# Second FFN layer ordered by part, the last Gelu written twice from PSUM, and ScalarE's last round peeled

## What was changed

The second layer is drawn by part: matmuls that read the high part of h (`HIGH`, c 0 and 2) and those that read the low part (`LOW`, c 1) are items of their own, placed from stage 11 on; the second Gelu is at stage 11 (13 before) and its copy at 13 (14 before). TensorE's wait for the banks of the late gates in round 0 is ahead of stage 7 (8 before). In the closing part ScalarE applies Gelu to the same PSUM bank twice, once into f16 and once into f32; the second layer sums into `score` in place of banks 2 and 3, in the order of parts, each output with its own signal and its own store. ScalarE's last round is peeled from the loop, and its last stage leaves out both tanh.

```diff
--- before.py
+++ after.py
@@ -378,16 +378,19 @@
         AMONG_M = 3
 
 
+        LAST_ROUND = T // UNROLL - 1
         HID = [("hidden", part) for part in range(6 * MB)]
         MASK = [("mask", m) for m in range(MB)]
-        W2 = [("out", part) for part in range(6 * MB)]
-        FILL = {0: W2[24:30], 1: [("logits", 0)], 2: [("logits", 1)], 3: W2[30:38], 4: HID[0:8], 5: HID[8:16],
-                6: HID[16:24], 7: MASK[0:4] + W2[38:42], 8: W2[42:48] + HID[24:27], 9: HID[27:35], 10: HID[35:43],
-                11: HID[43:48] + MASK[4:8], 12: W2[0:6], 13: W2[6:12], 14: W2[12:18], 15: W2[18:24]}
+        HIGH = [("high", (m, ob, c)) for m in range(MB) for ob in range(KB) for c in (0, 2)]
+        LOW = [("low", (m, ob)) for m in range(MB) for ob in range(KB)]
+        FILL = {0: HIGH[28:32] + LOW[8:10], 1: [("logits", 0)], 2: [("logits", 1)], 3: LOW[10:14], 4: HID[0:8], 5: HID[8:16],
+                6: HID[16:24], 7: MASK[0:4] + LOW[14:16] + HID[24:27], 8: HID[27:35], 9: HID[35:43], 10: HID[43:48] + MASK[4:8],
+                11: HIGH[0:8], 12: HIGH[8:14], 13: HIGH[14:16] + LOW[0:4], 14: LOW[4:6] + HIGH[16:22],
+                15: LOW[6:8] + HIGH[22:28]}
         UNREAD_AT = {0: 2, 1: 5, 2: 5}
-        EARLY_FILL = {5: 2, 6: 2, 9: 2, 10: 2, 11: 2}
-        EXPAND_AT, GELU_AT, HIGH_AT = (6, 7), (9, 13), (10, 14)
-        LOW_AT = {11: 0, 12: 1, 13: 2, 14: 3, 15: 4, 0: 5, 1: 6, 7: 7}
+        EARLY_FILL = {5: 2, 6: 2, 9: 2, 10: 2}
+        EXPAND_AT, GELU_AT, HIGH_AT = (6, 7), (9, 11), (10, 13)
+        LOW_AT = {11: 0, 12: 1, 13: 2, 14: 3, 15: 4, 0: 5, 1: 6, 6: 7}
 
         def bank_of(use):
             return (use + (use >= AFTER)) % NBANK
@@ -475,10 +478,13 @@
                         sp.dma_start(gate_tok[b * T:(b + 1) * T],
                                      gate_rows.rearrange("(g b) d -> b g d", b=NB4)[b].unsqueeze(0).broadcast_to([T, G, D])
                                      ).then_inc(gate_loaded, 16)
-            for g in range(G):
+            for g in range(G - 1):
                 sp.wait_ge(out_ready, KB * (g + 1))
                 sp.dma_start(out[:, :, g * P:(g + 1) * P], osb[:, :, g * P:(g + 1) * P]).then_inc(stored, 16)
-            sp.wait_ge(stored, 16 * G)
+            for ob in range(KB):
+                sp.wait_ge(out_ready, KB * (G - 1) + ob + 1)
+                sp.dma_start(out[:, ob, (G - 1) * P:G * P], osb[:, ob, (G - 1) * P:G * P]).then_inc(stored, 16)
+            sp.wait_ge(stored, 16 * (G - 1 + KB))
 
         @block.gpsimd
         def _(pool):
@@ -932,6 +938,8 @@
             def stage(i, n):
 
                 u, s = n // 4, n % 4
+                if s == 3 and i is LAST_ROUND and u == UNROLL - 1:
+                    return
                 if s == 3:
                     act.wait_ge(q_clipped, i * UNROLL + u + 2)
                     tanh_of(q_group[:, :, u], Q_UNIT[3])
@@ -964,12 +972,17 @@
                         elif n == 8:
                             drive_bias(3, 8, LATE, back)
                     stage(i, n)
-            with act.Fori(2, T // UNROLL) as i:
+            def later_round(i):
+
                 for n in range(4 * UNROLL):
                     if n % 4 == 0:
                         scale_all(i, n // 4)
                     group_round(i, n)
                     stage(i, n)
+
+            with act.Fori(2, LAST_ROUND) as i:
+                later_round(i)
+            later_round(LAST_ROUND)
             act.wait_ge(q_clipped, T + 1)
             nc.scalar.activation(q_high[:], q_flat, ACT.Copy, scale=Q_UNIT[3]).then_inc(q_high_ready, 1)
             act.wait_ge(dropped_ready, T // UNROLL)
@@ -977,9 +990,9 @@
                 expand(half)
             for half in range(2):
                 act.wait_ge(hidden_full, 2 * (T // UNROLL) + half + 1)
+                nc.scalar.activation(h_pair[:, 0, 4 * half:4 * half + 4].rearrange("p m n -> p (m n)"), bank[half][:], ACT.Gelu,
+                                     scale=1.0 / WSCALE).then_inc(h_high_ready, 1)
                 gelu(half)
-                act.wait_ge(h_ready, 2 * (T // UNROLL) + half - 1)
-                high_half(half)
 
         @block.tensor
         def _(pe):
@@ -1403,13 +1416,12 @@
                 if m % 4 == 3:
                     last.then_inc(hidden_full, 1)
 
-            def second_layer(part):
-
-                m, ob, c = part // 6, part % 6 // 3, part % 3
+            def second_layer(m, ob, c):
+
                 at = m * D + ob * P
                 last = mm(bank[2 + ob][:, 0:P], w2_pair[:, c // 2, at:at + P], h_pair[:, c % 2, m],
-                          m == 0 and c == 0, m == MB - 1 and c == 2, skip_group_check=True)
-                if part == 6 * MB - 1:
+                          m == 0 and c == 0, m == MB - 1 and c == 1, skip_group_check=True)
+                if m == MB - 1 and ob == KB - 1 and c == 1:
                     last.then_inc(out_full, 1)
 
             def logits(k):
@@ -1418,7 +1430,7 @@
                     last.then_inc(logits_done, 1)
 
             pe.wait_ge(mlp_split, 16)
-            def fill_in(i, n, items):
+            def fill_in(i, n, items, first=False):
 
                 for what, part in items:
                     if what == "logits":
@@ -1433,11 +1445,18 @@
                         if part % 4 == 0:
                             pe.wait_ge(dropx_ready, i * 2 + part // 4 + 1)
                         drop(part)
+                    elif what == "high":
+                        m, ob, c = part
+                        if m == 0 and ob == 0 and c == 0:
+                            pe.wait_ge(h_low_ready, i * MB + 4)
+                        elif m == 4 and ob == 0 and c == 0 and not first:
+                            pe.wait_ge(h_high_ready, i * 2)
+                        second_layer(m, ob, c)
                     else:
-                        m = part // 6
-                        if part % 6 == 0 and m != 4:
+                        m, ob = part
+                        if ob == 0 and m != 4:
                             pe.wait_ge(h_low_ready, i * MB + (m + 4 if n > 8 else m - 4))
-                        second_layer(part)
+                        second_layer(m, ob, 1)
 
             def couple(dst, part, src):
 
@@ -1454,7 +1473,7 @@
 
             pe.wait_ge(eye_ready, 2)
             pe.wait_ge(drive_low, KB * NH)
-            def stage(i, n, fillers, unread_count):
+            def stage(i, n, fillers, unread_count, first=False):
 
                 dst = score[:, n % 2]
                 stages = i * (4 * UNROLL) + n + 1
@@ -1467,7 +1486,7 @@
                 pe.wait_ge(th16_ready, stages)
                 for part in coup_parts:
                     couple(dst, part, th16)
-                fill_in(i, n, fillers[:early])
+                fill_in(i, n, fillers[:early], first)
                 if n % 4 == 0:
                     subtract_cubic(dst, stages)
                     pe.wait_ge(lo_ready, stages)
@@ -1477,7 +1496,7 @@
                     couple(dst, coup_parts[0], thlo)
                     last = subtract_cubic(dst, stages)
                 last.then_inc(coupled, 1)
-                fill_in(i, n, fillers[early:])
+                fill_in(i, n, fillers[early:], first)
                 for _ in range(unread_count):
                     mm(bank[NBANK - 1][:, 0:P], scaled_eye[:], scaled_eye[:], True, True)
                 if n == 4 * UNROLL - 1:
@@ -1487,10 +1506,10 @@
                 if n == 4:
                     for use in (LATE_N[0], LATE_Z[0]):
                         pe.wait_ge(free[bank_of(use)], count_of(use) + 1)
-                elif n == 8:
+                elif n == 7:
                     for use in (LATE_N[1], LATE_Z[1]):
                         pe.wait_ge(free[bank_of(use)], count_of(use) + 1)
-                stage(0, n, [item for item in FILL[n] if item[0] != "logits" and not (item[0] == "out" and item[1] >= 24)], 0)
+                stage(0, n, [item for item in FILL[n] if item[0] != "logits" and (n > 8 or item[0] not in ("high", "low"))], 0, True)
                 if n < 2:
                     late_gate(LATE_Z[1], wz_sb, 1, n)
                 elif n < 4:
@@ -1503,10 +1522,12 @@
             logits(0)
             logits(1)
             last_iter = T // UNROLL
-            for part in range(FILL[0][0][1], 6 * MB):
-                if part % 6 == 0 and part >= 30:
-                    pe.wait_ge(h_low_ready, last_iter * MB + part // 6 - 4)
-                second_layer(part)
+            for what, part in HIGH[28:32] + LOW[8:16]:
+                if what == "low":
+                    if part[1] == 0 and part[0] > 4:
+                        pe.wait_ge(h_low_ready, last_iter * MB + part[0] - 4)
+                    part = (*part, 1)
+                second_layer(*part)
             pe.wait_ge(q_low_ready, last_iter * KB + KB)
             for part in range(6 * MB):
                 hidden(part)
@@ -1514,11 +1535,24 @@
                     pe.wait_ge(dropx_ready, last_iter * 2 + part // 24 + 1)
```

(32 more changed lines are left out.)

## The computation

```python
def _derivative(q, p, drive, coupling, bias):
    i_couple = jnp.tanh(q) @ coupling.T
    dq = q - q ** 3 / 3.0 - p + drive + i_couple + bias
    dp = EPSILON * (q + ALPHA - BETA * p)
    return (dq, dp)
...
# _L0_ffn_ref
prob = jax.nn.softmax(xf @ Wr.T + br, axis=-1)
_, idx = jax.lax.top_k(prob, TOP_K)
...
h = jnp.einsum('nf,ibf->nib', xf, W1b)
h = jax.nn.gelu(h, approximate=False) * mask[:, :, None]
...
y = jnp.einsum('nib,fib->nf', h, W2b)
```

## Baseline

| | before |
|---|---|
| time, median of 3 (us) | 474.42 (474.3 to 475.43) |
| profiled execution: its time (us) | 474.39 |
| its span (us) | 472.6 |
| busy share PE / DVE / ACT | 97% / 82% / 67% |
| granted TensorE clock | 1.00 of full speed |

### One profiled run, no edit

How to read it: one execution, slowest core, us unless ns; L and a number is a source line. 1 busy time by engine, 2 the same in 40 slices (tenths; PEclk the granted TensorE clock), 3 DMA queues, 4 the chain that set the end, 5 groups by cost and what they waited for, 6 DMA issues and landing times.

```text
span 472.6 us, 13763 instructions
## 1 busy us (share of the span) xinstructions
PE 458.9 (97%) x5268; PEld 332.8 (70%) x5268; DVE 387.5 (82%) x1388; ACT 318.0 (67%) x955; POOL 47.5 (10%) x77
## 2 busy tenths in 40 slices
PE   6999999999999999999999999999999999999996
PEld 4455776467755776468735456788898888989986
DVE  4969885869758889998899979898888888788874
ACT  1678873788567884977669595666565656656563
POOL 3011240222210240214000000000000000000000
PEclk9999999999999999999999999999999999999999
DMA  7992411020202000000000000000000000000000
GB/s 277 418 407 78 111 37 57 28 61 23 67 1 67 22 0 2 0 2 1 1 0 2 0 1 0 3 3 3 3 11 1 11 1 11 1 11 12 0 12 24
DMA packets 10403, 20.91 MB, mean 44 GB/s; under 512 B 1472, under 2 KB 4992, under 8 KB 9728
## 3 DMA queue, kind: packets, MB, share of 16 engines
q1 hardware_dynamic: 9808, 19.89, 12.2%
q10 hardware_dynamic: 560, 0.60, 0.4%
HBM read 19.40 MB, written 1.08 MB: 43 GB/s over the span
## 4 chain that ended last, share of the span: by engine, by line
PE 87%; DVE 5%; ACT 4%; DMA 2%; issue 1%; POOL 1%; ACTq 0%; DVEq 0%
PE bank L987 56%; PE score L987 27%; PE spare L987 2%; DMA vec<-vecs 2%; POOL ptx L517 1%; ACT th L865 1%; ACT ptx L641 1%; ACT ao_sb L594 1%; DVE drive L1594 1%; DVE q_group L2383 0%; ACT x L541 0%; DVE drive L1598 0%; DVE acc L1686 0%; DVE drive L1749 0%; PE bank L1029 0%
## 5 line engine op out<-in xcount | busy, mean ns | idle before, releaser
L987 PE MATMUL bank<-x,pairs_store 128*128 128x512 f16 x384 | 86.3, 379 | 0.5 <-ACT x L541 0.4
L987 PEld LDWEIGHTS bank<-x,pairs_store 128*128 128x128 f16 x384 | 36.9, 98 | 43.4 <-issue 1.4
L517 POOL TENSOR_TENSOR ptx<-pt,ptx 32x256 f16<-32x256 f32 x62 | 43.1, 696 | 176.3 <-ACT ptx L641 172.9
L987 PE MATMUL score<-cub,neg_eye 128*128 128x64 f32 x256 | 55.5, 298 | 0.0
L594 ACT ACTIVATE big<-bank,head_b 128x512 f16<-128x512 f32 x60 | 39.8, 685 | 17.5 <-PE bank L987 17.1
L2256 DVE TENSOR_TENSOR thlo<-th 128x64 f16<-128x64 f32 x128 | 28.8, 225 | 24.8 <-ACT th L866 23.4
L987 PE MATMUL score<-th,coup_part 128*128 128x32 f16 x1024 | 46.2, 177 | 1.3 <-ACT th L865 0.2
L987 PE MATMUL bank<-pairs_store,ao_sb 128*128 128x256 f16 x360 | 43.0, 273 | 0.7 <-issue 0.2
L987 PE MATMUL bank<-pairs_store,x 128*128 128x512 f16 x192 | 43.4, 379 | 0.0
L865 ACT ACTIVATE th<-score 128x64 f16<-128x64 f32 x96 | 21.4, 223 | 31.5 <-PE score L987 28.4
L987 PEld LDWEIGHTS bank<-pairs_store,ao_sb 128*128 128x128 f16 x360 | 34.0, 98 | 7.5 <-DVE ao_sb L1787 1.5
(11 more groups left out here) (279 smaller groups left out, 1048.0 us busy)
## 6 DMA issues: line engine op xcount, KB each, us to landing
wqk_sb<-wqk SPq DMA_DIRECT2D x16, 256.0 KB, 2.7
wv_sb<-wv SPq DMA_DIRECT2D x4, 512.0 KB, 5.4
wo_sb<-wo SPq DMA_DIRECT2D x4, 512.0 KB, 4.1
f_sb<-ffn_w SPq DMA_DIRECT2D x2, 1024.0 KB, 14.7
ao_sb<-xtok SPq DMA_DIRECT2D x4, 256.0 KB, 5.8
x_sb<-xT SPq DMA_DIRECT2D x1, 1024.0 KB, 12.4
w_sb<-w1T SPq DMA_DIRECT2D x1, 1024.0 KB, 15.9
w_sb<-w2T SPq DMA_DIRECT2D x1, 1024.0 KB, 16.7
```

Source lines behind the costliest of these rows:

```text
L517: nc.gpsimd.tensor_tensor(ptx[s, 1, :, s], pt[s], ptx[s, 0, :, s], ALU.subtract).then_inc(ptx_ready, 1)
L987: return nc.tensor.matmul(dst, lhsT, rhs, start=start, stop=stop, **kw)
```

## Measured

New time over old: 0.997, so close to no change.

| | before | after |
|---|---|---|
| time, median of 22 runs each (us) | 474.57 | 473.25 |
| profiled execution: its time (us) | 474.39 | 473.33 |
| its span (us) | 472.6 | 471.5 |
| busy share PE / DVE / ACT | 97% / 82% / 67% | 98% / 82% / 67% |

The ratio is 0.997 with a 95% interval of 0.9961 to 0.9978, so the kernel is faster by 1.0 to 1.9 us. The medians differ by 1.32 us. The profiled executions differ by 1.1 us.

The account below looks back on a forecast made before the run. The prediction took the tanh and score-matmul chain to bound the loop, and TensorE, then Gelu, copy, split and 48 matmuls the closing part. Terms: loop 0, closing -1.3, moved wait +0.45, sum -0.85, so 473.5 us, range 472.7 to 474.7.

Parts of the forecast that it names:

- The loop gives nothing: In the 128 integration stages, shifting the filler matmuls between stages was forecast to change the time by 0.
- Start of the last hidden layer: In the closing part, 12 matmuls ahead instead of 24 and an earlier low part of q: start about 0.55 us sooner.
- The last second layer: In the closing part, high matmuls fill idle time, f16 comes straight from PSUM; last drains near 468.1 instead of 469.31.
- The store: At the kernel's end, a last store of half the size may give 0.1 us more.
- The moved wait: In round 0, TensorE waits for the late gate's tanh before the eighth stage instead of the ninth: about 0.45 us lost.
- The sum: Whole kernel: closing gain of 1.3 us less 0.45 us for the moved wait, -0.85 us, or 473.5 us.

## Review

### Why the prediction came out as it did

**Outcome and cause.** The kernel went from 474.57 to 473.25 us, where 473.5 (472.7 to 474.7) was forecast, most likely within 0.3% of the time before. The ratio is 0.997 with an interval of 0.9961 to 0.9978, so the measurement does not say on which side of 0.3% the change lies. The gain is all in the closing part, which became 1.7 us shorter, and 0.31 us of it are lost to one moved wait, that of TensorE for the two banks of the late gates in round 0, now ahead of stage 7 in place of 8. Three runs, each with one part of the change undone in the changed kernel, show where the 1.7 us come from. With 12 matmuls (into a bank that nobody reads) put back ahead of the last hidden layer, the first drain (the first output read from its finished sum) came 0.68 us later. With Gelu once and a copy, and the last 48 matmuls in the old order, it came 0.72 us later. With one store in place of two, the end behind it was 0.3 us longer. In time the three kernels took 473.74, 473.82 and 473.50 us; set against the kernel before, timed beside each, they lose 0.54, 0.66 and 0.30 us of the 1.32, in sum 1.5 us.

**The loop gives nothing.** Forecast: 0, as the chain through ScalarE's tanh binds and the fillers keep some slack. Right: with one half of the moved wait put back, the stretch from the first to the last clip of q (VectorE's operation that ends a step) took 159.62 us against 159.56 before. So the work that left the closing part cost at most about 0.06 us where it went, which scatter can account for, and 0.68 us where it stood.

**Start of the last hidden layer, 0.55 us sooner.** It was 0.68: the term was mis-sized, as the forecast took VectorE's low part of q for what ends last. TensorE ends last: in the changed kernel the two subtractions that make the low part begin at 462.03 and take 0.49 us, done at 462.52, while the hidden layer begins at 462.70 behind the 12 matmuls. So all of 12 times 0.057 us counts. The forecast also gave an earlier ScalarE a part in it, and that holds only with the 12 gone: with the closing tanh put back the first drain came 0.26 us later, but with the 12 put back and no tanh the hidden layer began 2.09 us after the clip, the same as before the change.

**The last second layer.** Forecast: its high matmuls fill the idle time, and the end is bound by Gelu, Gelu and four splits; drain near 468.1 by the clock of the trace before. The mechanism was right for the first half and wrong for the end. The last split ends at 468.04 in the changed kernel, but the chain shows 44 matmuls in a row without a wait up to the drain at 468.48, so TensorE binds, if by only about 0.2 us (the last of the 44 starts near 468.24). Counted from the last clip the drain came at 7.19 us where 7.4 was forecast (468.1 - 460.70): 1.42 us sooner than before and not 1.2. Gelu once and a copy, with the order by part kept, gave 473.25 us, the same median, and a drain 0.19 us later. So most of what the new last layer gains comes from the order of its matmuls (0.53 us, the difference of two runs), and the second Gelu adds 0.19.

**The store, 0.1 us.** It is 0.3: the term was mis-sized. The forecast put 0.1 on the smaller size; 128 KB took 2.3 us to land and 64 KB 1.8.

**The moved wait, 0.45 us.** It is 0.31. The cubic matmul was forecast at 306.5 by the clock of the trace before and came at 306.52 in a trace that ran 0.12 us late by then, so at 306.40: with all operands there, TensorE went from its first coupling matmul to the cubic one in 0.31 us (306.21 to 306.52), where it had taken 0.50 before (305.29 to 305.79). That leaves a shift of 0.61, and about 0.3 of it is the time that VectorE had been late by, as the forecast said. Splitting the wait so that the z gate's bank is awaited a stage later gave 472.89 us, the best of all runs here.

**The sum.** It was -1.3 + 0.45 = -0.85. Measured by segments, scatter left out, it is -1.7 + 0.31 + 0.06 = -1.3, and the medians say the same. The start of the hidden layer, the last layer and the store were all counted small, and the loss was counted large. The forecast time was nearer (0.25 us off) than the forecast gain (0.47 off), and that is luck: it started from 474.42, the median of three runs, where 22 runs gave 474.57, and it rounded 473.57 to 473.5.

**What one matmul costs here.** At the granted clock of 1.00 of full speed (2.4 GHz) the 12 matmuls put back moved the hidden layer by 0.68 us, 57 ns each, with their weight loads. The Trainium skill, "TensorE: Matmul & The Clock Gate", section "Back-to-back issue gap", puts a sustained stream of weight load and matmul at about 81 ns each for 128 columns, and the isolated gap at 128 / 2.4 + 2.5, about 56 ns. The second figure holds here and the first does not. By the first the same 12 would have been worth 0.97 us, an estimate from that page.

### What to carry to other kernels

When a loop bound by a chain has slack in one engine, move that engine's work out of the closing part into it: in the closing part each matmul cost its full 57 ns here, in the loop nearly nothing. In the tail, order the work by which operand is ready first, not by block; that hides a convert-and-split chain without making it shorter. And a wait moved for one bank should name only that bank: the second bank, which is first written at stage 11, was awaited at stage 7 all the same, and that cost 0.31 us of the gain.

### What was not expected of the hardware

- Stores of half the size landed 0.5 us sooner, counted from the start of their issue (1.8 against 2.3 us), but the end of the kernel moved by only 0.3 us; the last issue itself ended no sooner.
- Twelve matmuls with weight loads of 128x128 took 0.68 us, 57 ns each, while one alone stands in the timeline with 0.22 us; only the step from one start to the next says what one costs.
